# A small GpSimd memset behind every indirect gather of a four-layer graph network

### What is the reference?

```python
edge_index = jnp.stack([src, dst])
h = jnp.maximum(_layernorm(x, axis=-1), 0.0)
x = x + _L0_gnn_ref(h, ...)   # attention, 4 heads: xl[src] + xr[dst], softmax by dst, segment_sum
h = jnp.maximum(_layernorm(x, axis=-1), 0.0)
x = x + _L1_gnn_ref(h, ...)   # w * support[col] summed by row, and w * support[row] summed by col
h = jnp.maximum(_layernorm(x, axis=-1), 0.0)
x = x + _L2_gnn_ref(h, ...)   # twice: segment_sum(x[src] @ W_msg + b_msg, dst) + x @ W_self + b_self
h = jnp.maximum(_layernorm(x, axis=-1), 0.0)
x = x + _L3_gnn_ref(h, ...)   # attention, 8 heads: softmax by dst of s_u[src] + s_v[dst], segment_sum
return x
```

### Which lines change?

GpSimd gets a strip of 192 float columns behind the used part of region A. After each gather it waits until the memset issued after the gather before is done, and then issues a memset of that strip. One count is given to the semaphore at the start of a stage and taken back at its end. This holds for all five gather stages.

```diff
         A256, B256, C256 = (tiles(A, D), tiles(B, D), tiles(C, D))
+        breath = A[:, NT * D + 100:NT * D + 292]
...
         s_meta = sem('s_meta')
+        s_breath = sem('s_breath')
...
                         g.indirect_dma_start(out=rows_of(b * per + j), out_offset=None, in_=table, in_offset=bass.IndirectOffsetOnAxis(ap=idx[:, column:column + 1], axis=0)).then_inc(s_rows[b].sem, 16)
+                        g.wait_ge(s_breath, 1)
+                        g.sem_inc(s_breath, -1)
+                        g.memset(breath, 0.0).then_inc(s_breath, 1)
+            g.sem_inc(s_breath, 1)
             for t_ in turns(g, steps, ring, 1):
...
                 if t_.has(1):
                     fetch(t_.at(1))
+            g.wait_ge(s_breath, 1)
+            g.sem_inc(s_breath, -1)
```

### What does the profiler show before the change?

How to read it: one execution, slowest core, us unless ns; L and a number is a source line. 1 busy time by engine, 2 the same in 40 slices (tenths; PEclk the granted TensorE clock), 3 DMA queues, 4 the chain that set the end, 5 groups by cost and what they waited for, 6 DMA issues and landing times. The chain is left out here.

```text
span 10397.6 us, 129034 instructions
## 1 busy us (share of the span) xinstructions
PE 6003.1 (58%) x24639; PEld 4783.2 (46%) x24640; DVE 4854.2 (47%) x14032; ACT 2034.5 (20%) x5514; POOL 5373.2 (52%) x5365
## 2 busy tenths in 40 slices
PE   4788887574756656645555345555455554555544
PEld 2677786453544444433333234433343343444433
DVE  6444445777544444435555333334333342444455
ACT  2111111584322222210000100001000030222223
POOL 3555553000038888876666466663666514554530
PEclk9788778898877777766666677777777765666667
DMA  4554446564047777774444333332333325766654
GB/s 150 162 160 156 155 156 197 186 202 145 14 83 105 104 105 105 104 109 135 140 142 132 117 90 91 89 89 81 90 90 89 102 74 173 226 219 217 219 182 155
DMA packets 863438, 1388.69 MB, mean 134 GB/s; under 512 B 114550, under 2 KB 516804, under 8 KB 862996
## 3 DMA queue, kind: packets, MB, share of 16 engines
q0 software_dynamic: 315328, 634.04, 26.9%
q1 hardware_dynamic: 366180, 501.57, 14.9%
q10 hardware_dynamic: 181488, 248.03, 7.3%
HBM read 955.84 MB, written 427.35 MB: 133 GB/s over the span
## 5 line engine op out<-in xcount | busy, mean ns | idle before, releaser
L1028 POOL DMA_INDIRECT regionB<-table,gather_rows x3136 | 3057.2, 975 | 2184.9 <-POOLq L1025 1323.6
L1763 POOL DMA_INDIRECT scatter_sums<-regionC,idx x880 | 1385.8, 1575 | 306.1 <-issue 241.3
L1128 PE MATMUL ps_p<-regionB,hot 128*128 x3520 | 1013.7, 447 | 857.0 <-DVE regionC L1189 552.4
L1128 PEld LDWEIGHTS ps_p<-regionB,hot 128*128 128x128 f32 x3520 | 787.7, 228 | 1059.0 <-issue 928.4
L1128 PE MATMUL ps_p<-regionC,hot 128*128 x1760 | 621.5, 499 | 561.0 <-issue 484.5
L1028 POOL DMA_INDIRECT regionC<-table,gather_rows x784 | 748.1, 954 | 370.3 <-issue 226.0
L2105 PE MATMUL ps_p<-regionA 128*128 128x264 f32 x1760 | 609.1, 516 | 518.9 <-PEq L2100 280.3
L1128 PEld LDWEIGHTS ps_p<-regionC,hot 128*128 128x128 f32 x1760 | 424.0, 250 | 758.6 <-issue 697.0
L1836 PE MATMUL psC<-regionC 128*128 128x128 f32 x1760 | 372.4, 378 | 660.4 <-PEq L1834 656.1
L2105 PEld LDWEIGHTS ps_p<-regionA 128*128 128x128 f32 x1760 | 444.4, 261 | 661.8 <-issue 416.5
L1836 PEld LDWEIGHTS psC<-regionC 128*128 128x128 f32 x1760 | 320.1, 272 | 762.0 <-issue 761.8
(11 more groups left out here) (365 smaller groups left out, 9951.1 us busy)
## 6 DMA issues: line engine op xcount, KB each, us to landing
regionA<-edge_rows SPq DMA_DIRECT2D x440, 256.0 KB, 3.3
regionA<-edge_rows ACTq DMA_DIRECT2D x440, 256.0 KB
edge_rows<-regionB SPq DMA_DIRECT2D x196, 512.0 KB
edge_rows<-regionB SPq DMA_DIRECT2D x392, 256.0 KB
regionC<-srcrow_d SPq DMA_DIRECT2D x220, 256.0 KB
scatter_sums<-zero_rows ACTq DMA_DIRECT2D x8, 6400.0 KB, 41.5
regionB<-table,gather_rows POOLq DMA_INDIRECT x3136
regionA<-scatter_sums ACTq DMA_DIRECT2D x49, 1024.0 KB
```

Of the source, the lines that this page charges most:

```text
L1028: g.indirect_dma_start(out=rows_of(b * per + j), out_offset=None, in_=table, in_offset=bass.IndirectOffsetOnAxis(ap=idx[:, column:column + ...
L1128: x = te.matmul(ps[(u.c * VG + j) % NB], hot[:, b, 2 * j + k, :], at_tile(G, slot[j] * 2 + k), start=k == 0, stop=k == 1)
L1763: g.indirect_dma_start(out=scat, out_offset=bass.IndirectOffsetOnAxis(ap=idx[:, b, j:j + 1], axis=0), in_=sums[:, b, j, :], in_offset=None ...
```

### What were the times without the change?

| | |
|---|---|
| time, median of 3 | 10443.06 us (10428.68 to 10443.15) |
| the profiled execution | 10399.35 us, span 10397.6 us |
| PE / PEld busy | 58% / 46% |
| DVE / ACT / POOL busy | 47% / 20% / 52% |
| software DMA queue (gathers and scatters) | 634.04 MB, 26.9% of 16 engines |

### What was predicted before the run?

It took GpSimd's gather pace to bound the three plain passes: 2,352 gathers times 0.10 us are 235 us, ring waits absorb part, about 105 us remain, and the attention stages hide theirs. Forecast 10,548 us, range 10,410 to 10,690.

### What happened to the run time?

The kernel now needs 2.4% less time.

The changed kernel took 10174.46 us (median; 10135.93 to 10213.2), the kernel before, on the same chip, 10424.95 us (10390.84 to 10445.08). The ratio is 0.9758, with a 95% interval of 0.9736 to 0.978: 2.4% faster, where 10,548 us was forecast. The profiled execution took 10109.7 us (10399.35 before).

A forecast was written before the change was run, and what follows sets the result against it.

The forecast's parts named there:

- in the last layer GpSimd waits 523.1 us for buffers, in the first attention 464.4 us: there the memset is hidden: Last layer and first attention: GpSimd's buffer waits of 523.1 and 464.4 us would hide the memsets, adding no time.
- 2,352 gathers times 0.10 us are 235 us; … I take half: about 105 us more: Three plain passes of layers 1 and 2: memsets cost 235 us, ring waits absorb part, leaving about 105 us more.
- The price: Plain passes: a memset behind a gather adds about 0.10 us, judged from an earlier 128-column memset of 204 ns.
- the share that the waits take up: Plain passes: waits for a free ring buffer absorb part of the memsets' 235 us; half was taken.
- the pace of GpSimd's gathers: Plain passes of layers 1 and 2: GpSimd's 784 gathers per pass, about 1.47 us each, set the order, not TensorE.
- spaced gathers land sooner: Three plain passes: ring waits fall by half, more than the memsets cost; near 10,300 us; chance of faster 0.27.

### Why was the prediction wrong?

**The main cause.** The memset lengthens the step from one gather to the next from 1.25 to 1.39 us, and with the gathers so spaced the two attention stages finish earlier: 1460.9 to 1298.6 us and 1553.3 to 1402.2 us. It is the step, not the memset: with a memset of one column in all stages the step stayed at 1.25 us and the gain was gone (ratio 1.0091); with 336 columns in the attention stages alone the step was 1.50 us and the kernel took 0.9529 of the time of the kernel before; with one column behind every second gather there, waited for at once, the mean step was 1.55 us and the ratio 0.9662. The step is the time from the start of one gather to the start of the next where GpSimd waits for no buffer. Nor is it the bytes moved: with half the bytes of each row fetched the first attention took 1452.0 us instead of 1460.9.

**The step that failed: "in the last layer GpSimd waits 523.1 us for buffers, in the first attention 464.4 us: there the memset is hidden".** By this the two attention stages entered the sum with a change of nothing; they became 162 and 151 us shorter. The reading was right as far as it went: GpSimd had time to spare there, and the memsets cost these stages nothing. What was missing is the other direction, what GpSimd's pace does to the engines it waits for. In the kernel before, SyncE waited 1079 of 1462 us of the first attention for VectorE's use of rows that had landed, and GpSimd, whenever it got free groups, mostly issued four or eight gathers back to back and then stood still. In this stage VectorE adds TensorE's product (L1317) to the gathered rows, TensorE transposes what comes of it (L1329), ScalarE copies the result (L1298) and TensorE makes the scores from the copy (L1342). The end of one burst of eight, with these engines (timeline of the kernel before):
```profile
886.57 0.63 PE L1329 MATMUL psF<-ident,feat 128*128 128x128 f32 x4
887.35 0.33 ACTq L1292 DMA_DIRECT2D regionB<-rrow_d  x1
...
889.19 1.03 PE L1317 MATMUL psX<-regionA,regionB 128*128 x4
889.65 0.95 POOL L1028 DMA_INDIRECT regionB<-table,gather_rows  x1 [0.30 <-issue]
890.90 0.94 POOL L1028 DMA_INDIRECT regionB<-table,gather_rows  x1 [0.30 <-issue]
892.15 0.94 POOL L1028 DMA_INDIRECT regionB<-table,gather_rows  x1 [0.30 <-issue]
893.38 0.60 ACT L1298 ACTIVATE featT<-psF 128x512 f32<-128x512 f32 x1 [7.60 <-ACTq L1297]
...
894.12 1.03 PE L1342 MATMUL psL<-att_cols,featT 128*128 128x4 f32 x8 [3.90 <-ACT featT L1298]
894.94 0.69 DVE L1394 TENSOR_TENSOR feat<-regionB,psX 128x512 f32<-128x512 f32 x1 [7.04 <-DVEq L1393]
```
The four transposes of L1329 end at 887.20 us by the trace's model. ScalarE has issued a load by 887.68; from then on its copy waits for the transposes alone, and it starts at 893.38, 0.29 us after the burst's last gather. VectorE waits 7.04 us, until 894.94, for the product of L1317 that came before the one shown. TensorE then has nothing to do for 3.90 us. The Trainium skill, "Perfetto Trace Analysis", section "Tensor Engine Instruction (MATMUL, LD_WEIGHTS)", says that the end of a matmul in a profile is estimated from its size, and that the semaphore follows once PSUM has acknowledged the data; the trace agrees with that order, with 887.20 us for the modelled end and 893.27 us for the semaphore's update. So this can't tell whether TensorE worked late or its signal came late.

TensorE's busy time and granted clock around that pause, kernel before (stretch, its length, busy us, granted clock, DMA share, GB/s):
```profile
883.00:888.00 5.00, 5.00 (x38) 1.00 0.58 185
888.00:893.00 5.00, 2.22 (x17) 1.00 0.74 257
...
895.00:912.00 17.00, 15.11 (x58) 0.51 0.33 110
912.00:920.00 8.00, 8.00 (x62) 0.97 0.52 167
```
After the pause the clock falls to half, 1.2 instead of 2.4 GHz, for 17 us, and the matmuls behind it take almost twice as long (1.91 instead of 1.03 us for four of L1317): by this estimate a pause of 3.90 us costs some 7.5 us more, half of the 15.11 us busy there. Over the first attention the records of the granted clock show half speed for 614 us before, 401 after the change, 362 with a memset of 336 columns; the pauses of TensorE over 2 us add up to 144, 76 and 73 us. The 213 us less at half speed are about the 108 us less of TensorE's busy time (half of 213), and 54 us less idle time are the rest of the 162.

The next table shows how late ScalarE's copy starts after the transposes' modelled end, by the number of gathers started in the 6 us before that end. It covers the first attention, where there are 440 copies, each for two gathered tiles, and counts the three of four that have no load of ScalarE's ahead of them (so not the copy at 893.38 above, but the next, at 894.95). The delay holds that of a late copy just ahead too. An entry gives the mean in us, and how many started over 2 us late. The rows are the kernel before; half the bytes of each row; a memset of one column; the changed kernel (192 columns); 192 and 336 columns in the attention stages alone; and one column behind every second gather.

| kernel | step, us | up to 2 gathers | 3 | 4 | 5 or more | over 2 us late, of 330 | over 4 us |
|---|---|---|---|---|---|---|---|
| before | 1.25 | 0.13, 0 of 99 | 0.89, 14 of 83 | 2.59, 58 of 120 | 4.45, 26 of 28 | 98 | 52 |
| half the bytes | 1.25 | 0.13, 0 of 105 | 0.91, 13 of 84 | 2.52, 43 of 107 | 4.08, 28 of 34 | 84 | 52 |
| one column | 1.25 | 0.13, 0 of 116 | 1.25, 22 of 84 | 2.23, 32 of 92 | 4.69, 33 of 38 | 87 | 57 |
| 192 columns | 1.39 | 0.13, 0 of 34 | 0.29, 2 of 84 | 2.24, 76 of 196 | 3.77, 11 of 16 | 89 | 40 |
| 192, attention alone | 1.39 | 0.13, 0 of 45 | 0.53, 6 of 86 | 2.30, 87 of 187 | 3.25, 11 of 12 | 104 | 41 |
| 336, attention alone | 1.50 | 0.13, 0 of 3 | 0.15, 0 of 112 | 0.23, 5 of 215 | none | 5 | 0 |
| every second | 1.25 and 1.85 | 0.13, 0 of 6 | 0.14, 0 of 150 | 0.15, 0 of 174 | none | 0 | 0 |

The late starts go with bursts of gathers, and they all but vanish where the step is 1.50 us or 1.55 in the mean. (With three register loads behind each gather, which left the step at 1.25 us, 81 of 330 were over 2 us late; with two waited memsets of one column, 2.10 us, none.) Since these kernels differ in the gathers' spacing, it is the gathers that bring the lateness and not the other way round.

**What this leaves open.** That the spacing makes the stages shorter is shown; that it does so through the late signals is only argued. At 192 columns the starts over 2 us late don't become fewer (98 before, 89 and 104 in the two kernels with 192 columns; mean 1.58 us before, 1.60 in the changed kernel), although the stage gained 162 and 137 us. What became fewer is the starts over 4 us late (52 to 40 and 41) and the pauses of TensorE over 2 us (37 to 22 and 16). Nor does the stage keep falling as the late starts vanish: it took 1281 us with 336 columns and 1320 with one column behind every second gather, but in these two GpSimd waits for next to nothing, so the issue of gathers bounds them. How much of the gain comes from earlier signals isn't settled, in the last layer least of all, where they weren't counted. Also open is what a gather and TensorE's signals share; only the bytes are ruled out. And the kernel with one column in all stages was 0.9% slower, 36 us of that in the last layer, without a change of step; no run explains it.

**The plain passes: "2,352 gathers times 0.10 us are 235 us; … I take half: about 105 us more".** Half of 235 is 118, not 105. The price was too low, because the memset of 192 columns took 0.28 us, where the forecast took it for a little more than the 0.20 us of one of 128 columns, and the share that the waits take up was put far too small. At 0.14 us for each gather the memsets add 110 us to GpSimd's issue in each pass, and the passes grew by 18, 10 and 10 us. In the first pass of layer 2 (5868 to 7012 us, 1.46 us for each gather; the forecast read 5920 to 7110 and 1.47) GpSimd's idle time beyond the fixed gaps fell from about 141 to about 42 us, which took up nearly all of it. With the memset left out of the plain passes they took 1130.1, 1145.0 and 1144.2 us again, within some 2 us of before. What the passes did pay isn't explained by the step: with a memset of one column, which left it at 1.25 us, they grew by 14, 12 and 17 us. So the pace of GpSimd's gathers didn't set the order there, as had been said. In that pass of the kernel before, TensorE waited for VectorE's additions, and no wait for rows stands among its waits:
```profile
PE ps_p L1128 <- DVE regionC L1189: 280.7, 34, 21.4
```

**The other way, "spaced gathers land sooner", with 10,300 us.** The direction was right, the place and the mechanism weren't. It looked for the gain in the plain passes, which lost. And gathers didn't land sooner: in the first attention the median time from the end of a gather instruction to the end of its last packet was 1.64 us before and 1.72 after, in the last layer about 2.3 and 2.5.

**The size.** The forecast had +105 us in the plain passes and nothing elsewhere; measured were +38 there and −313 in the attention stages.

### What carries over to other kernels?

An engine with time to spare can still slow the engines it waits for by the way it spends its work, as GpSimd did here: where transfers come in bursts into a full ring, and the consumers pause during the bursts, spacing the issue is worth a run, at the price of nothing but spare time. Look at the consumers' waits in the timeline beside the bursts, and at the clock behind each pause, rather than at shares of busy time. Space only until the issuing engine has no wait left: at a step of 2.10 us the first attention took 1803.7 us instead of 1460.9. And leave out the stages that gain nothing by it, as the plain passes here.

### What did the runs show of the hardware?

- A gather of 128 rows by GpSimd took the same 0.95 us or so (median) at 512 bytes and at 1 KB for each row, and the next one started 0.30 us after its end.
- A small memset on GpSimd between two gathers costs less than its length: it took 0.11 us for one column, 0.28 for 192, 0.39 for 336, with a gap of 0.16 to 0.19 us behind it in place of 0.30, so the step grew by 0, 0.14 and 0.25 us. Behind a memset that was waited for at once, the next gather started 0.79 us after its end; three register loads behind each gather left the step as it was.
- Beside VectorE's large compare (L1386, 903.60 to 904.35 us, after) a memset took 0.79 us:
```profile
903.60 0.75 DVE L1386 TENSOR_SCALAR regionB<-regionB,lane_no 128x1024 f32<-128x1024 bf16 x1
...
903.74 0.79 POOL L1033 MEMSET regionA<- 128x192 f32 x1
```
It ends 0.18 us after the compare. In the first attention 38 memsets took 0.69 to 0.82 us, all begun while such a compare ran; the 727 that no such compare touched took at most 0.29. The Trainium skill, "SBUF — State Buffer", section "Who interferes with whom", says that a tensor_scalar of VectorE in a 2-port mode and GpSimd exclude each other on a shared pair of ports; the trace agrees, with 0.79 instead of 0.28 us, though no row names the mode of this compare.
